# First stage: the state's part of y summed in PSUM, with C times its decay made per head

**Trace summary.** The page is one execution under the profiler, slowest core; times in us unless marked ns, Lnnn a source line. Parts: engine busy times, 40 slices in busy tenths (PEclk is TensorE's granted clock), DMA queues, the critical chain, the costliest instruction groups (busy, mean ns, idle before and its releaser), DMA issues. The chain is left out here.

```text
span 258.3 us, 4390 instructions; the slowest of 8 cores (256.0 to 258.3 us)
## 1 busy us (share of the span) xinstructions
PE 231.2 (90%) x1535; PEld 191.6 (74%) x1535; DVE 168.3 (65%) x360; ACT 156.6 (61%) x307; POOL 135.0 (52%) x172
## 2 busy tenths in 40 slices
PE   7899999987599996799798999988999699999981
PEld 7788778975375665487476554666999699999980
DVE  2885593768478999847466332482548876777764
ACT  6558775337457776845347988727586166466521
POOL 5136394456019766558760555674555265596202
PEclk9999999999999999979999999999999989999998
DMA  5996000000000000000399500000006334350001
GB/s 139 346 343 219 3 0 3 0 3 0 3 3 0 1 0 0 1 3 0 115 306 314 242 0 4 0 3 3 0 3 244 122 124 154 122 213 3 1 0 41
DMA packets 3333, 19.88 MB, mean 77 GB/s; under 512 B 1008, under 2 KB 1264, under 8 KB 2032
## 3 DMA queue, kind: packets, MB, share of 16 engines
q1 hardware_dynamic: 3312, 19.61, 22.4%
HBM read 19.34 MB, written 0.26 MB: 76 GB/s over the span
## 5 line engine op out<-in xcount | busy, mean ns | idle before, releaser
L86 PE MATMUL ffn_bank<-ffn_xT_hi,all_w_lo 128*128 128x256 f32 (+2 forms) x136 | 39.9, 293 | 0.0
L320 POOL TENSOR_TENSOR all_w_lo<-all_w,third_w_hi 128x512 fp32r<-128x512 f32 x16 | 22.4, 1427 | 14.9 <-ACT third_w_hi L316 14.9
L320 POOL TENSOR_TENSOR all_w_lo<-all_w,ffn_w_hi 128x512 fp32r<-128x512 f32 x16 | 22.1, 1410 | 14.5 <-ACT ffn_w_hi L316 14.5
L437 ACT ACTIVATE ffn_h_hi<-ffn_h 128x512 fp32r<-128x512 f32 x16 | 10.1, 632 | 28.2 <-DVE ffn_h L519 28.2
L86 PEld LDWEIGHTS ffn_bank<-ffn_xT_hi,all_w_lo 128*128 128x128 f32 (+1 forms) x136 | 26.1, 192 | 0.5
L1299 POOL TENSOR_TENSOR ffn_h_lo<-ffn_h,ffn_h_hi 128x512 fp32r<-128x512 f32 x14 | 19.0, 1354 | 8.0 <-ACT ffn_h_hi L1353 7.8
L84 PE MATMUL ffn_bank<-ffn_xT_hi,ffn_w_hi 128*128 128x256 f32 x64 | 19.0, 297 | 2.2 <-DVE ffn_h L519 2.2
L891 POOL TENSOR_TENSOR attn_at<-attn_at,attn_tri 128x256 f32<-128x256 f32 (+1 forms) x12 | 10.9, 915 | 17.8 <-ACT attn_at L951 17.8
L522 DVE TENSOR_TENSOR ffn_h_lo<-ffn_h,ffn_h_hi 128x512 fp32r<-128x512 f32 x16 | 11.7, 734 | 11.2 <-ACT ffn_h_hi L437 11.2
L85 PE MATMUL ffn_bank<-ffn_xT_lo,ffn_w_hi 128*128 128x256 f32 x64 | 18.7, 292 | 0.0
L84 PE MATMUL ffn_bank<-ffn_xT_hi,third_w_hi 128*128 128x256 f32 x64 | 18.0, 282 | 0.7 <-DVE ffn_xT_lo L250 0.7
(11 more groups left out here) (376 smaller groups left out, 764.3 us busy)
## 6 DMA issues: line engine op xcount, KB each, us to landing
all_w<-w SPq DMA_DIRECT2D x8, 1536.0 KB, 7.9
all_w<-w SPq DMA_DIRECT2D x1, 3216.0 KB, 17.8
attn_staged<-w SPq DMA_DIRECT2D x3, 512.0 KB, 8.3
all_w<-w SPq DMA_DIRECT2D x1, 1024.0 KB, 20.6
all_x<-x SPq DMA_DIRECT2D x2, 256.0 KB, 3.6
attn_staged<-w SPq DMA_DIRECT2D x1, 280.0 KB, 6.4
out<-all_x SPq DMA_DIRECT2D x2, 128.0 KB, 1.7
all_carry<-carry SPq DMA_DIRECT2D x1, 0.5 KB, 9.5
```

Of the source, the lines that this page charges most:

```text
L86: return pe.matmul(out, w_lo, x_hi, start=False, stop=stop, skip_group_check=True)
L320: return eng.tensor_tensor(self.lo[:, at, cols], self.staged[:, at, cols], self.hi[e % len(self.hi)][:, cols], ALU.subtract)
```

**Starting point.**

| what | value |
|---|---|
| time, median of 2 runs | 260.23 us (260.15 to 260.31) |
| the profiled execution's own time | 260.02 us |
| span of its slowest core | 258.3 us (cores 256.0 to 258.3) |
| TensorE matmul busy | 231.2 us, 90% |
| VectorE busy | 168.3 us, 65% |
| ScalarE busy | 156.6 us, 61% |
| GpSimd busy | 135.0 us, 52% |
| granted TensorE clock, slowest core | 0.984 of full speed |

**Reference program.**

```python
Y_diag = jnp.einsum('bclhn,bcshn,bhcls,bcshp->bclhp', C, B, L, x)
states = jnp.einsum('bclhn,bhcl,bclhp->bchpn', B, decay_states, x)
...
new_states = jnp.einsum('bhzc,bchpn->bzhpn', decay_chunk[:, :, :c, 1:c + 1], states)
Y_off = jnp.einsum('bclhn,bchpn,bhcl->bclhp', C, new_states, jnp.exp(A_cumsum))
return (Y_diag + Y_off).reshape(b, s, h, p)
...
y = y + x * D[None, None, :, None]
y = y * jax.nn.silu(z_flat)
return u + jnp.einsum('bse,de->bsd', y, out_proj_w)
```

**Patch.** The decays from a chunk's start are now made per head on all 128 partitions, for the last three chunks alone (`LATER` is 384 tokens), in 8 steps in place of 4. VectorE multiplies them by `cT`, two heads at a time, ahead of the chunk loop. In the loop, TensorE multiplies each head's state by that product, straight into the bank `yd`. The bank `yo`, `t1` and `y1` are gone, and `y2` reads `yd`.

```diff
-        et = c.sb("et", [P, KI, TOK])
+        LATER = TOK - P
+        ce = c.sb("ce", [P, H1, LATER])
...
-            for f in range(KI):
-                yield "ET", f
+            for h in range(H1):
+                yield "ET", h
...
-                "Y": [(("yo", max(t, 1)), "t1", max(t, 1))] * (t != 1) + [(("yd", t), "y1" if t else "y2", t if t else 1)],
+                "Y": [(("yd", t), "y2", t + 1)],
...
-                        act.activation(et[:, t, :], bank_of("et", t)[:, :], ACT.Exp).then_inc(sems["et"], 1)
+                        act.activation(ce[:, t, :], bank_of("et", t)[:, 0:LATER], ACT.Exp).then_inc(sems["et"], 1)
...
+                    if what == "ET" and t % 2:
+
+                        dve.wait_ge(sems["cT"], 1)
+                        dve.wait_ge(sems["et"], t + 1)
+                        dve.tensor_tensor(ce[:, t - 1:t + 1, :], ce[:, t - 1:t + 1, :],
+                                          cT[:, P:TOK].unsqueeze(1).broadcast_to([P, 2, LATER]), ALU.mult)\
+                           .then_inc(sems["ce"], 1)
...
                         if t:
-                            dve.wait_ge(sems["t1"], t)
-                            dve.tensor_tensor(y1[:, :, :], yd, t1[:, :, :], ALU.add).then_inc(sems["y1"], 1)
-                            dve.wait_ge(sems["y1"], t)
                             dve.wait_ge(sems["y_hi"], t)
                             dve.wait_ge(sems["y_lo"], t)
                         dve.wait_ge(sems["zs"], KI)
-                        dve.tensor_tensor(y2[:, :, :], y1[:, :, :] if t else yd, zs[:, :, tok], ALU.mult)\
+                        dve.tensor_tensor(y2[:, :, :], by_feature(bank_of("yd", t)[:, :]), zs[:, :, tok], ALU.mult)\
                            .then_inc(sems["y2"], 1)
-                        if t + 1 < NT:
-
-                            dve.wait_ge(sems["yo_full"], t + 1)
-                            dve.wait_ge(sems["et"], KI)
-                            if t:
-                                dve.wait_ge(sems["y1"], t)
-                            dve.tensor_tensor(t1[:, :, :], by_feature(bank_of("yo", t + 1)[:, :]), et[:, :, next_tok], ALU.mult)\
-                               .then_inc(sems["t1"], 1)
...
-                        pe.matmul(claim(pe, "et", t)[:, :], sel_f[:, 2 * t:2 * t + 2, :].rearrange("p a d -> p (a d)"),
-                                  cum[:, :], start=True, stop=True).then_inc(sems["et_full"], 1)
+                        pe.matmul(claim(pe, "et", t)[:, 0:LATER], sel[:, t, :], cum[:, P:TOK],
+                                  start=True, stop=True).then_inc(sems["et_full"], 1)
...
-                        def from_state(chunk_):
-                            out = claim(pe, "yo", chunk_)
-                            pe.wait_ge(sems["st"], chunk_)
-                            for f in range(KI):
-                                ins = pe.matmul(out[:, f * P:(f + 1) * P], st[:, chunk_ - 1, f * P:(f + 1) * P],
-                                                cT[:, chunk_ * P:(chunk_ + 1) * P], start=True, stop=True,
-                                                skip_group_check=True)
-                            ins.then_inc(sems["yo_full"], 1)
-
-                        if t != 1:
-                            from_state(max(t, 1))
...
                         pe.wait_ge(sems["m"], t + 1)
+                        if t:
+                            pe.wait_ge(sems["st"], t)
+                            pe.wait_ge(sems["ce"], H1 // 2)
                         for h in range(H1):
-                            at = h % 2 * D1
-                            ins = pe.matmul(out[at:at + D1, h // 2 * P:(h // 2 + 1) * P], xs[:, t, h * D1:(h + 1) * D1],
-                                            el[:, t, h, :], start=False, stop=True, skip_group_check=True)
+                            own = out[h % 2 * D1:(h % 2 + 1) * D1, h // 2 * P:(h // 2 + 1) * P]
+                            if t:
+                                pe.matmul(own, st[:, t - 1, h * D1:(h + 1) * D1], ce[:, h, (t - 1) * P:t * P],
+                                          start=False, stop=False, skip_group_check=True)
+                            ins = pe.matmul(own, xs[:, t, h * D1:(h + 1) * D1], el[:, t, h, :], start=False, stop=True,
+                                            skip_group_check=True)
```

More of the change, by code:

```diff
@@ L1578, in mamba @@
         keep_da, sel = route_const.keep_w, route_const.sel
-        sel_f = c.sb("sel_f", [P, H1, D1], F32R)
         stats = c.sb("stats", [P, NT, 6])
@@ L1609, in mamba @@
         sd = staged[:, WB:WB + INNER]
-        t1, y1 = (staged[:, WB + i * INNER:WB + (i + 1) * INNER].rearrange("p (k l) -> p k l", k=KI) for i in (1, 2))
         y2 = past_hi[:, WZ:WZ + INNER].rearrange("p (k l) -> p k l", k=KI)
@@ L1618, in mamba @@
             "decay_full", "decay", "carried", "el_full", "el", "et_full", "et", "g_full",
-            "m", "skip", "xdec", "yo_full", "st_full", "yd_full", "sd", "t1", "st", "y1", "y2", "y_hi", "y_lo", "v_full",
+            "m", "skip", "xdec", "st_full", "yd_full", "sd", "st", "ce", "y2", "y_hi", "y_lo", "v_full",
             "w2_hi")}
@@ L1843, in _ @@
                 route_const.spread(act)
-                act.activation(sel_f[:, :, :], route_const.pick[:, 0:H1].unsqueeze(2).broadcast_to([P, H1, D1]), ACT.Copy)\
-                   .then_inc(sems["sel"], 1)
                 split_hi(range(1))
@@ L2042, in _ @@
                     if what == "Y":
-                        tok, next_tok = (slice(t_ * P, (t_ + 1) * P) for t_ in (t, t + 1))
-                        yd = by_feature(bank_of("yd", t)[:, :])
+                        tok = slice(t * P, (t + 1) * P)
                         dve.wait_ge(sems["yd_full"], t + 1)
                         if t:
-                            dve.wait_ge(sems["t1"], t)
-                            dve.tensor_tensor(y1[:, :, :], yd, t1[:, :, :], ALU.add).then_inc(sems["y1"], 1)
-                            dve.wait_ge(sems["y1"], t)
                             dve.wait_ge(sems["y_hi"], t)
@@ L2133, in _ @@
                         out = claim(pe, "el", t)
-                        pe.wait_ge(sems["sel"], 2)
+                        pe.wait_ge(sems["sel"], 1)
                         pe.wait_ge(sems["const"], 6)
```

**Predicted.** TensorE was taken to set the pace in the first stage's chunk loop. The terms +0.9 +0.5 +0.5 -1.2 gave +0.7 us at most, +0.4 likeliest, hence 260.6 us, range 258.9 to 262.6.

**Effect.** Slower: a run takes 2.2% more time than it did.

The changed kernel takes 266.35 us (median of 11 runs) where the kernel before takes 260.21 us (median of 10): a ratio of 1.0223, 95% interval 1.0197 to 1.025. The medians hold some runs in which cores of a die were slow as a whole, whatever the kernel; the ratio leaves them out.

A forecast was written before the change was run, and what follows sets the result against it.

The forecast's parts named there:

- The late first y2: Ahead of the chunk loop: VectorE's first y2, and the first projection with it, 1 to 2 us later, partly hidden; +0.5 us.
- 1 us of slack on TensorE: Ahead of the first projection: the 1 us that TensorE's order now leaves, said to hide part of y2's delay.
- The products themselves: On VectorE: four products of 768 columns, 5 to 7 us in all, against 4.12 us of idle ahead of y2.
- The half-wide matmuls: Chunk loop, TensorE: two in a row go to the same column half, costing 0.3 us a chunk, 0.9 us in all.
- a lost pairing: Chunk loop: half-wide matmuls no longer pair, 2.2 us a chunk become 4.4, three times, time 266; slower by over 2%: 0.04.
- the rival: Strongest other side: half-wide matmuls on TensorE no longer run side by side, time 266 us; slower by over 2%: 0.04.
- The longer ET steps: Ahead of the loop: decays grow from 4x512 to 8x384 columns, about 1 us more on ScalarE, 0.5 us on TensorE.
- The gain from dropping y1: Last chain on VectorE, ahead of the last output projection: with the sum ready in PSUM, about 1.2 us shorter.

**Why the prediction was wrong.**

The forecast was 260.6 us, within 258.9 to 262.6; measured were 266.35 us, a ratio of 1.0223. The main cause: four new products on VectorE, made beside GpSimd's work, delay the first y2 (the gated y of the first chunk, without which it can't be projected). TensorE waits 2.33 us ahead of the first projection and on half of the cores loses its clock over it. With GpSimd's four skip products (the input times D) moved ahead, and nothing else changed, the kernel took 261.13 us, a ratio of 1.0043 to the kernel before.

- **The late first y2 was the step that failed.** It was put at 1 to 2 us, partly hidden by 1 us of slack on TensorE, 0.5 us in the sum. The products themselves were sized right, 5 to 7 us forecast and 6.41 measured; against the 4.12 us of idle that VectorE had there, that alone makes 2.3 us, above the 1 to 2. And the list stopped there. The queue ahead of y2 also got 0.55 us of waiting for the first exponentials and a weight split that takes 3.30 us in place of 2.35, as it too now meets GpSimd. y2 came 3.7 us late, counted from the start of the ET steps (14.08 us in place of 10.36). Of the slack of 1 us about 0.2 us is seen: the first projection came 3.5 us late (16.20 us in place of 12.70), and TensorE stood still for 2.33 us of it.
- **The clock was missing from the sum.** Four of eight cores ran at half clock after the idle and needed 14.35 to 14.59 us from the first to the last projection, where the other four needed 12.98: 1.4 to 1.6 us more in the profiled run. In five other runs two or four cores had a lower mean clock, 0.944 to 0.956, than any core of the profiled one (0.971). With the idle filled by throwaway matmuls the clock stayed whole, and the kernel took 263.59 us, a ratio of 1.0125: about 2.5 us of the 5.8 us lost are the clock. From there to the run with GpSimd's skip products moved (1.0043) it is about 2.1 us more, the wait itself; by the traces the last projection comes 2.6 us earlier there, 26.6 us after the ET start in place of 29.2.
- **The half-wide matmuls cost next to nothing**, where 0.9 us was put on them and a lost pairing was named as the strongest way to 266 us. A chunk's 32 half-wide records take 1.95 us (43.77 to 45.72); two matmuls in a row on one half of the columns still overlap with their neighbours. A chunk's period on a core at full clock is 4.89 us (49.55 to 54.44 on core 0), against 4.86 us before. The time that was named for the rival nearly came true, for another reason.
- **The longer ET steps** were put at 0.5 us on TensorE and 1 us on ScalarE. ScalarE's exponentials went from 2.07 to 3.17 us, as forecast; TensorE's part was 0.3 us short, as it reached the chunk loop 0.8 us later, counted from their start (8.13 us in place of 7.35).
- **The gain from dropping y1** was put at 1.2 us, though y1 itself took 0.67. At full clock the stretch from the first to the last projection got shorter by 0.5 us (13.50 to 12.98 us): the wait ahead of the last projection fell only from 1.58 to 1.07 us. On the slowest core the last y2 is ready at 60.67 us, but ScalarE's y_hi waits until 61.92 for the projection of the chunk before, which still reads y_hi's buffer: a wait that the longer chain had hidden.

That VectorE's order decides, and not its amount of work, is shown by a run with the same products, the same GpSimd order, and two operations that the kernel before has too (the third and the fourth chunk's decays times a bank, 1.21 us each) moved behind the first and the second chunk's y_lo: no idle ahead of the first projection, clock whole, 261.64 us, a ratio of 1.0046. Leaving the products out altogether gave 262.01 us, a ratio of 1.0057, no better than the two reorderings.

VectorE's product of two SBUF operands took 0.95 us with GpSimd still and 1.79 us beside it. The Trainium skill's "SBUF — State Buffer" (section "SBUF: two separate sides") states that of such a VectorE operation and a GpSimd operation that reads SBUF, whichever starts first holds a shared pair of ports for its whole instruction, and the other waits. The trace agrees in that both engines are slowed together: GpSimd's skip products take 1.04 us each when VectorE leaves them alone, and in the changed kernel three of the four took about 1.75 us. The two lengths alone, 0.95 and 1.04, add up to 1.99 us, a little more than was measured.

After an idle of 2.33 us, four cores were granted half their clock. The Trainium skill's "TensorE: Matmul & The Clock Gate" (section "What's actually happening") says that "the default state is throttled, and activity releases the throttle". The run with the idle filled agrees: granted clock 1.00 through the loop on all eight cores. Why the other four cores kept their clock over the same idle, no run here shows.

What stays open: in the three kernels without the idle (two operations moved back, GpSimd's skip products moved ahead, the new products left out), the time is still 0.4 to 0.6% (1.1 to 1.5 us) slower than before. Of this 0.4 us is seen, as the last projection comes 26.6 us after the ET start in place of 26.2; the cause of the rest is not known.

**What to carry to other kernels.**

Work that is moved ahead of a loop off the bounding engine isn't free there: write down the whole queue of the engine that gets it, up to the first result that the loop waits for, with every operation that meets GpSimd at its contended length. If that sum exceeds the idle, put the work behind the first result or move GpSimd's work out of its way; each alone brought this kernel to within 0.5% of the kernel before. And where a wait newly opens on TensorE, price the clock beside it: here it was about as dear as the wait (2.5 us and 2.1 us).

**What the runs showed of the hardware.**

- Half-wide matmuls in the order left, left, right, right ran as fast as strictly alternating ones: 32 records in 1.95 us, against 16 records in 1.09 us, in the kernel before, for the alternating order.
- The same idle of 2.33 us, at the same place of the program, took the clock on four cores and left it on the other four, in one execution.
- The slowdown beside GpSimd depends on a microsecond of timing: the same weight split of two times 512 columns took 2.35 us before, 3.30 us in the changed kernel, and 1.28 us in the two kernels (two operations moved back, skip products moved ahead) where it ran ahead of GpSimd's next operation.
